# Routing, payload and attention rebuilt with folded value weights; the second shared expert whole in the last stage

## The chip, the cores and the metric

The kernel runs on one core of one Trainium2 chip. The metric is device time in microseconds (us) of one execution; lower is better. The engines of a core run their own queues in order and meet at semaphores: PE (TensorE), ACT (ScalarE), DVE (VectorE), POOL (GpSimd) and SP, which here only issues DMAs.

## The reference

The input is 16 sequences of 512 tokens of width 128. Three sublayers follow one another: a mixture-of-experts layer, attention, and the same mixture again. The layer norms have no weights.

```python
def ffn(x):                       # x: normalised tokens [8192, 128], E = 8, F = 256
    scores = x @ router           # two experts for each token, gate = sigmoid(score)
    r = x[None] * gates[:, :, None]             # gate 0 for experts that were not picked
    h = silu(einsum(r, w_in_e)) * einsum(r, w_swiglu_e)
    shared = (silu(x @ w_in_sh.T) * (x @ w_sw_sh.T)) @ w_out_sh.T
    return shared + einsum(h, w_out_e).sum(experts)
def attn(x):                      # D = 128, key tiles of 128, softmax inside each tile
    q, k, v = x @ Wq.T + bq, x @ Wk.T + bk, x @ Wv.T + bv
    w = softmax(einsum(q, k_tiles) / sqrt(D))
    out = einsum(w, v_tiles) / (w.sum() + 1e-6)
    return out @ Wo.T + bo
x = x + 0.5 * ffn(layernorm(x))
x = x + attn(layernorm(x))
x = x + 0.5 * ffn(layernorm(x))
```

## The kernel before

All tokens stay in SBUF in `X`. A block is four tiles of 128 tokens (one sequence), so there are 16 blocks. Six program blocks run one after the other, each closed by a meeting of all engines:

- **Preparation**: weights are loaded, turned and split into a high and a low part for one-pass matmuls.
- **Stage 1**, for each block: layer norm (`dve_norm`), transposes (`pe_route`), router scores, the two best experts (`dve_top`), the row of each pair in its expert's region (`pe_rank`, `dve_place`), the payload (token times gate, one copy for each pick, plus the result row: 129 words) and eight indirect DMAs by POOL that scatter it into the DRAM tensor `pairs` (`pool_scatter`, L599). Beside it runs the shared expert: `pe_shared_up` (12 matmuls of 512 columns), Silu, a product, `pe_shared_down` (16 matmul instructions), an addition into `X`. At the end `dve_table` builds the list of expert tiles, and `sp_pad` fills up each region.
- **Experts** (`experts`): 136 tiles of 128 rows are loaded from `pairs`, put through up, Silu, product, transposes and down, and scattered into `results`.
- **Attention**: the two result rows of each token are loaded and added to `X`; then norm, queries, keys, values, scores, softmax inside each key tile, `times_values`, the output projection with `Wo`, the residual, and the routing of the second mixture for the same block.
- **Experts** again, and a **last stage** with the second shared expert, the result rows and the stores.

Every engine's order is written out by hand: a `body` is unrolled over the blocks, and in it each engine works on several blocks at different steps (in stage 1 DVE takes the norm of block i+1, the top picks and the payload of block i, the addition of block i-1). An engine that meets a wait stands, with everything behind it in its queue. In stage 1 PE's order for one turn of the loop is: up(i), transposes(i+1), down(i-1), rank(i), score(i+1); the payload has two buffers, so DVE's `dve_payload` waits for the scatters of block i-2. In attention a block's place in its expert region follows four turns after its scores.

Of the kernel before, what the change touches and what calls it, by code (L numbers as in the profile page):

```python
# [21 lines left out]
class Steps:  # L30

    def __init__(self, eng, sem, n=0):
        self.eng, self.sem, self.base, self.n, self.last = eng, sem, 0, n, None

    def did(self, ins):
        ins.then_inc(self.sem, 1)
        self.n += 1  # L40
        self.last = None
        return ins

    def signals(self, ins, sem, count):

        ins.then_inc(sem, 1)
        self.last = sem, count

    def mark(self):
        return self.last or (self.sem, self.base + self.n)  # L50

    def settle(self):
        self.eng.wait_ge(*self.mark())

class At:

    def __init__(self, i, buf, uses, total):  # L60
        self.i, self.buf, self.uses = i, buf, uses
        self.live = not isinstance(i, int) or 0 <= i < total

def unrolled(total, ahead, behind, body, n=2):

    for i in range(-ahead, total + behind):
        body(lambda k: At(i + k, (i + k) % n, (i + k) // n, total))

def due(count):

    return not isinstance(count, int) or count > 0

def macaron(nc, batch, wq, bq, wk, bk, wv, bv, wo, bo, router, w_in_sh, w_out_sh, w_sw_sh,
# [13 lines left out]
    PARTS = 4  # L90
    SPAN = 2 * SLOTS
    DUMMY = 8
    assert NT - TOPK * T <= DUMMY
    ROW = D + 1
    PADS = TOPK * N
    SCALE = float(D) ** -0.5

# [6 lines left out]
    with ExitStack() as ctx:  # L104
        def sb(name, shape, dt=F32):
            return ctx.enter_context(nc.sbuf_tensor(name, shape, dt))
# [12 lines left out]
        XTH = sb("XTH", [P, 2, W], F32R)  # L119
        XTL = sb("XTL", [P, 2, W], F32R)  # L120
# [6 lines left out]
        WT4 = sb("WT4", [P, 4, D])  # L127
# [3 lines left out]
        bias_row = sb("bias_row", [1, 2, D])  # L131
        bias_parts = sb("bias_parts", [1, 2, 2, D], F32R)
        one_row = sb("one_row", [1, P], F32R)
# [4 lines left out]
        region = sb("region", [P, E])  # L138
        dest = sb("dest", [P, TOPK, T], I32)
        pad_rows = sb("pad_rows", [P, E, ROW])  # L140
        pad_at = sb("pad_at", [1, E], I32)
        next_row = sb("next_row", [P, E])
# [3 lines left out]
        tile_no = sb("tile_no", [1, NT])  # L146
        upto = sb("upto", [1, E, E])
        tile_i = sb("tile_i", [1, NT], I32)
        expert_of = sb("expert_of", [1, NT])
        packed = sb("packed", [1, NT])  # L150
        words_f = sb("words_f", [1, NT // SLOTS])
        words_of = sb("words_of", [1, NT // SLOTS], I32)
        places = sb("places", [1, SLOTS])
        row_of = sb("row_of", [1, NT], I32)
        tcnt = sb("tcnt", [1, 4, E])
# [4 lines left out]
        XN = sb("XN", [P, 2, BT, D])  # L160
        XT32 = sb("XT32", [P, 2, W])
        ST = sb("ST", [P, 2, BT, 6])
        MV = sb("MV", [P, 2, BT, 2])
        SD = sb("SD", [P, 2, BT])
        RST = sb("RST", [P, 2, BT])
# [4 lines left out]
        GATE = sb("GATE", [P, 2, BT, TOPK])  # L170
# [4 lines left out]
        POS = sb("POS", [P, 2, BT, TOPK], U32)  # L175
        PAY = sb("PAY", [P, 2, TOPK, BT, ROW])

        arena = sb("arena", [P, 3584])

        def view(at, *shape):
            size = 1
            for n in shape:
                size *= n
            v = arena[:, at:at + size]
            if len(shape) == 1:
                return v
            names = "abc"[:len(shape)]
            return v.rearrange(f"p ({' '.join(names)}) -> p {' '.join(names)}", **dict(zip(names, shape)))

        XS = view(0, SLOTS, ROW)
        YO = view(SLOTS * ROW, SLOTS, D)
# [50 lines left out]
        def tile_of(buf, t):  # L243
            return buf[:, t:t + 1, :] if isinstance(t, int) else buf[:, ds(t, 1), :]
# [1062 lines left out]
```

## Time and profile before

| | |
|---|---|
| median of 3 runs | 1099.53 us (1099.45 to 1236.46) |
| the profiled execution | 1100.7 us, of which the span from first to last instruction is 1098.9 us |
| mean granted TensorE clock | 0.920 of 2.4 GHz |
| busy share of the span | PE 83%, DVE 65%, ACT 58%, POOL 54% |
| share by stage | preparation 17.8, stage 1 192.4, experts 226.3, attention 341.4, experts 228.3, last stage 92.7 us |

A busy share is a mean over stages with different limits, so each stage is read by itself. Matmuls overlap and their ends are modelled: what a series of them takes is read from start to start.

### The profile page before, as it was taken

How to read it: one execution, taken by the hardware profiler on the slowest of the kernel's cores; microseconds unless marked ns; L12 is line 12 of the kernel's file. 1: busy time of each engine (PE TensorE's matmuls, PEld its weight loads, DVE VectorE, ACT ScalarE, POOL GpSimd, SP SyncE). 2: the span in 40 equal slices, each digit the busy share in tenths (PEclk: the TensorE clock that was granted, in tenths of full speed). 3: DMA queues.
4: the chain of work that ended last, by engine and by line, in shares of the span. 5: the costliest groups of instructions: out<-in, count | busy, mean ns of one | idle time of the engine just before them, and what ended most of it. 6: DMA issues, size and time to landing. Idle time of an engine off the chain costs nothing. (4 is left out here: it accounts for less than half of the span.)

```text
span 1098.9 us, 19732 instructions
## 1 busy us (share of the span) xinstructions
PE 912.3 (83%) x5226; PEld 695.8 (63%) x5226; DVE 713.5 (65%) x2690; ACT 634.1 (58%) x1836; POOL 590.0 (54%) x625
## 2 busy tenths in 40 slices
PE   3877685299999996689999999960599999996997
PEld 2667574288888885245555555540488887884886
DVE  3897775355555553467999999874255555553676
ACT  3766652155555654488888888840355655553332
POOL 1577777366656564200566666577356665664222
PEclk9898867599999998699999999985699999997999
DMA  7411111223323332201212210011132332222355
GB/s 211 132 52 53 52 52 49 63 81 86 85 84 87 84 86 72 77 29 30 66 52 73 66 57 32 30 44 58 54 87 84 86 85 83 83 83 71 116 155 152
DMA packets 114509, 84.59 MB, mean 77 GB/s; under 512 B 15202, under 2 KB 105444, under 8 KB 114404
## 3 DMA queue, kind: packets, MB, share of 16 engines
q1 hardware_dynamic: 95808, 47.89, 16.2%
q0 software_dynamic: 16896, 34.77, 9.4%
q8 instruction: 50, 0.82, 0.3%
q10 hardware_dynamic: 1700, 0.66, 0.3%
q14 instruction: 55, 0.45, 0.1%
HBM read 42.74 MB, written 40.51 MB: 76 GB/s over the span
## 5 line engine op out<-in xcount | busy, mean ns | idle before, releaser
L796 POOL DMA_INDIRECT results<-arena x272 | 262.6, 965 | 193.9 <-DVE arena L781 192.4
L599 POOL DMA_INDIRECT pairs<-PAY,POS x256 | 254.5, 994 | 131.2 <-issue 78.3
L775 DVE TENSOR_TENSOR H<-bank,SG 128x256 f32<-128x256 f32 x272 | 115.6, 425 | 118.6 <-ACT SG L822 116.9
L874 PEld LDWEIGHTS bank<-WOE,HT 128*128 128x128 f32 x1088 | 146.8, 191 | 49.7 <-issue 44.7
L874 PE MATMUL bank<-WOE,HT 128*128 x1088 | 171.6, 281 | 2.3 <-ACT HT L826 2.3
L822 ACT ACTIVATE SG<-bank 128x256 f32<-128x256 f32 x272 | 104.3, 383 | 91.9 <-PE bank L864 91.1
L826 ACT ACTIVATE HT<-bank 128x256 f32<-128x256 f32 x272 | 104.5, 384 | 83.4 <-PE bank L880 83.3
L786 DVE TENSOR_TENSOR XSL<-bank,XSH 128x128 fp32r<-128x128 f32 x272 | 79.4, 292 | 101.5 <-ACT XSH L830 101.5
L862 PE MATMUL bank<-WEH,XSL 128*128 x272 | 132.4, 487 | 2.5 <-DVE XSL L786 0.2
L885 PE MATMUL bank<-ident,arena 128*128 128x128 f32 x272 | 77.0, 283 | 62.5 <-DMA arena<-pairs 62.1
L830 ACT ACTIVATE XSH<-bank 128x128 fp32r<-128x128 f32 x272 | 74.2, 273 | 69.3 <-PE bank L885 69.3
L864 PE MATMUL bank<-WEH,XSH 128*128 x272 | 108.9, 401 | 0.0
L863 PE MATMUL bank<-WEL,XSH 128*128 x272 | 108.5, 399 | 0.0
L880 PE MATMUL bank<-ident,H 128*128 128x128 f32 x544 | 104.4, 274 | 0.0
L1050 ACT ACTIVATE big<-bank,NM 128x128 f32<-128x128 f32 x256 | 90.3, 378 | 20.9 <-DVE NM L948 20.7
L906 POOL TENSOR_TENSOR Y<-Y 128x512 f32<-128x512 f32 x32 | 42.1, 1317 | 111.2 <-DMA Y<-results 111.2
L885 PEld LDWEIGHTS bank<-ident,arena 128*128 128x128 f32 x272 | 38.7, 142 | 68.6 <-DMA arena<-pairs 67.9
L640 PE MATMUL bank<-WOS,arena 128*128 128x128 f32 x512 | 71.3, 299 | 10.7 <-DVE X L646 10.7
L781 DVE TENSOR_SCALAR arena<-bank 128x128 f32<-128x128 f32 x272 | 76.5, 281 | 4.5 <-PE bank L874 4.5
L640 PEld LDWEIGHTS bank<-WOS,arena 128*128 128x128 f32 x512 | 69.8, 216 | 12.5 <-issue 11.3
L1137 PE MATMUL bank<-arena,V 128*128 128x512 f32 x128 | 67.9, 615 | 8.7 <-ACT arena L1059 8.6
L615 PE MATMUL bank<-XTH,SHL 128*128 128x512 f32 x128 | 59.3, 463 | 12.5 <-DVE XTL L541 12.5
(154 smaller groups left out, 1820.6 us busy)
## 6 DMA issues: line engine op xcount, KB each, us to landing
arena<-pairs SPq DMA_DIRECT2D x272, 64.5 KB, 1.9
Y<-results SPq DMA_DIRECT2D x64, 256.0 KB, 3.2
results<-arena POOLq DMA_INDIRECT x272
X<-L_attn_batch SPq DMA_DIRECT2D x16, 256.0 KB, 3.0
pairs<-PAY,POS POOLq DMA_INDIRECT x256, 2.4
out<-X SPq DMA_DIRECT2D x16, 256.0 KB, 3.4
pairs<-pad_rows SPq DMA_DIRECT2D x16, 64.5 KB, 3.1
big<-L_ffn_w_in_eDF SPq DMA_DIRECT2D x1, 1024.0 KB, 5.7
```

What stands on the lines that cost most here:

```text
L599: pool.indirect_dma_start(pairs, bass.IndirectOffsetOnAxis(ap=POS[:, b.buf, j, c:c + 1], axis=0), PAY[:, b.buf, c, j, :], None).then_inc(s ...
L640: mm = pe.matmul(chunk(bank[6], j), SHH_T[:, b.buf, c * W + j * P:c * W + (j + 1) * P], WOS[:, c, :], start=(c == 0), stop=(c == FC - 1))
L775: st.signals(dve.tensor_tensor(H[:, t.buf % 2, :], bank[2 + t.buf % 2][:, F:2 * F], SG[:, t.buf % 2, :], ALU.mult), k["e_hid"], done + t.i ...
L796: pool.indirect_dma_start(results, bass.IndirectOffsetOnAxis(ap=XS[:, t.buf, D:D + 1].bitcast(U32), axis=0), YO[:, t.buf, :], None).then_i ...
L822: act.activation(SG[:, t.buf % 2, :], bank[2 + t.buf % 2][:, 0:F], ACT.Silu)\
L826: act.activation(HT[:, ld.buf % 2, :], bank[4 + ld.buf % 2][:, 0:F], ACT.Copy)\
L862: pe.matmul(ps, lo, WEH[:, ds(e * 2 * F, 2 * F)], start=True, stop=False)
L863: pe.matmul(ps, hi, WEL[:, ds(e * 2 * F, 2 * F)], start=False, stop=False)
L864: pe.matmul(ps, hi, WEH[:, ds(e * 2 * F, 2 * F)], start=False, stop=True)\
L874: mm = pe.matmul(bank[6 + od.buf % 2][:, 0:D], HT[:, od.buf % 2, c * P:(c + 1) * P], WOE[:, ds(e * FC * D + c * D, D)], start=(c == 0), st ...
L880: mm = pe.transpose(chunk(bank[4 + ld.buf % 2], c), H[:, ld.buf % 2, c * P:(c + 1) * P], ident[:, :])
L885: pe.transpose(bank[nx.buf % 2][:, 0:P], XS[:, nx.buf, 0:D], ident[:, :])\
```

## The change

Nearly every line of the kernel is new. What is computed is the same. In parts:

- **Preparation joins stage 1.** The first block's input is loaded alone and first, the others in larger groups; weights follow on SP's queue and are turned while the first blocks run.
- **The payload loses its gate.** A row of `pairs` has 130 words: normalised token, result row, gate. `norm` writes it straight into `PAY` (four buffers in stage 1, three in attention), ACT (stage 1) or POOL (attention) makes the second copy. The gate is applied by the experts: as the scale of the Silu and as the scalar of the product on DVE (`scalar_tensor_tensor`).
- **Stage 1's order is new** on every engine (below). Standard deviations are taken for groups of blocks, with five table switches of ACT in place of one in each turn.
- **Attention.** `Wo` is folded into the value weights once (`fold_weights`), and the two biases ride in a matmul with two rows, so the projection, its copy and three of four bias matmuls of a block fall away; `attend` takes the probabilities as the stationary operand, 16 products of 128 columns for a block in place of 4 of 512. The inverse deviation is `Exp(-0.5 Ln(var + eps))` and the gate `1 / (1 + Exp(-s))`, so all of ACT's functions come from one table. The normalisation moves from DVE to ACT, the addition of the result rows from DVE to POOL, the kept transposes are copied by ACT straight to `XTR`. Queries, keys and values have two buffers, and a block's place follows three turns after its scores.
- **Last stage.** Same order; the result rows have four buffers (were two), a store goes out three turns later (were two). `EARLY = 0`: none of the second shared expert is done earlier.

Core of the diff (added lines; stage 1: ACT, DVE, PE; experts: DVE, ACT; attention: POOL, DVE, ACT's deviation, PE):

```diff
+AT_DEST, AT_GATE = D, D + 1
+ROW = D + 2
...
+SENT = BT * TOPK * 16
+RB = 4
+AB = 3
...
+    def copies(b):
+        act.wait_ge(k["xt_turned"], b + 1)
+        if b >= RB:
+            act.wait_ge(k["xt_split"], b - RB + 1)
+        act.activation(XT1[:, b % RB, :], bank[0][:, :], ACT.Copy).then_inc(k["xt_copied"], 1)
+        if b >= RB:
+            act.wait_ge(k["up1"], b - RB + 1)
+        act.activation(XTH[:, b % RB, :], bank[0][:, :], ACT.Copy).then_inc(k["xt_high"], 1)
+        act.wait_ge(k["normed"], b + 1)
+        act.activation(PAY[:, b % RB, 1, :, 0:D], PAY[:, b % RB, 0, :, 0:D], ACT.Copy).then_inc(k["pay1"], 1)
...
+    for i in range(-2, NB + 2):
+        if 0 <= i + 1 < NB:
+            gate(i + 1)
+        if 0 <= i + 2 < NB:
+            copies(i + 2)
...
+        if 0 <= i - 1 < NB:
+            silu(i - 1, 0)
+            silu(i - 1, 1)
...
+    def norm(b):
+        if b in FIRST_OF:
+            inverse(FIRST_OF[b])
+        if b >= RB:
...
+        for j in range(BT):
+            t = BT * b + j
+            ins = dve.tensor_scalar(PAY[:, b % RB, 0, j:j + 1, 0:D], x_tile(b, j), MV[:, t, 0:1],
+                                    RST[:, t:t + 1], ALU.subtract, ALU.mult)
+        ins.then_inc(k["normed"], 1)
...
+    for i in range(-2, NB + 2):
+        if 0 <= i + 1 < NB:
...
+            dve_top(dve, st, i + 1)
+            dve_pick(dve, st, i + 1)
+            gate(i + 1)
+        if 0 <= i < NB:
+            low(i)
+        if 0 <= i + 1 < NB:
+            dve_place(dve, st, i + 1, (i + 1) % RB)
+        if 0 <= i + 2 < NB:
+            norm(i + 2)
+        if i == -2:
+            for b in range(1, GROUPS[1][1]):
+                moments(b)
+        if i == -1:
+            shared_weights()
+        if i == 0:
+            value_weights()
+        if 0 <= i - 1 < NB:
+            product(i - 1, 0)
+            product(i - 1, 1)
+        if 0 <= i - 2 < NB:
+            add(i - 2)
+        if GROUPS[1][1] <= i + 6 < NB:
+            moments(i + 6)
+        if 7 <= i < 11:
+            weights_low(i - 7)
...
+    def fold_weights():
+        pe.wait_ge(k["bias_loaded"], 6 * 16)
+        pe.wait_ge(k["prep_split"], 1)
+        pe.matmul(bank[5][:, 0:D], wqo[:, 2, :], WT[:, 2, :], start=True, stop=True)
+        pe.matmul(bank[5][0:2, D:2 * D], bv2[:, :], WT[:, 2, :], start=True, stop=True)\
+          .then_inc(k["prep_folded"], 1)
...
+    for i in range(-2, NB + 2):
+        if 0 <= i + 1 < NB:
+            if i + 1 == 0:
+                pe.wait_ge(k["prep_done"], 2)
+            pe_rank(pe, i + 1)
+        if 0 <= i + 2 < NB:
+            turn(i + 2)
+        if 0 <= i - 1 < NB:
+            up(i - 1, 0)
+        if 0 <= i + 2 < NB:
+            if i + 2 == 0:
+                pe.wait_ge(k["router_loaded"], 16)
+            pe_score(pe, i + 2, XT1[:, (i + 2) % RB, :])
+        if 0 <= i - 1 < NB:
+            up(i - 1, 1)
+        if 0 <= i - 2 < NB:
+            down(i - 2)
+        if i == -1:
+            turn_weights()
+        if i == 0:
+            fold_weights()
...
+        for i in range(-2, NT + 2):
+            if 0 <= i < NT:
+                dve.wait_ge(k["e_silu"], done + i + 1)
+                dve.scalar_tensor_tensor(out=H[:, i % 2, :], in0=bank[2 + i % 2][:, F:2 * F], scalar=gate(i),
+                                         in1=SG[:, i % 2, :], op0=ALU.mult, op1=ALU.mult)\
+                   .then_inc(k["e_hid"], 1)
...
+        for i in range(-2, NT + 1):
+            if 0 <= i < NT:
+                act.wait_ge(k["e_up"], done + i + 1)
+                act.activation(SG[:, i % 2, :], bank[2 + i % 2][:, 0:F], ACT.Silu, scale=gate(i))\
                    .then_inc(k["e_silu"], 1)
...
+    def total(b):
+        pool.wait_ge(y_loaded[b % 2], 32 * (b // 2 + 1))
+        pool.tensor_tensor(Y2[:, b % 2, 0, :, :], Y2[:, b % 2, 0, :, :], Y2[:, b % 2, 1, :, :], ALU.add)\
+            .then_inc(k["summed"], 1)
+    def added(b):
+        pool.wait_ge(k["summed"], b + 1)
+        pool.tensor_tensor(x_block(b), x_block(b), Y2[:, b % 2, 0, :, :], ALU.add)\
+            .then_inc(k["a_added"], 1)
+    def second(b):
+        pool.wait_ge(k["normed"], NB + b + 1)
+        pool.tensor_copy(PAY[:, b % AB, :, :, AT_DEST:AT_DEST + 1].bitcast(I32),
+                         dest[:, :, BT * b:BT * b + BT].unsqueeze(3))
+        pool.tensor_copy(PAY[:, b % AB, 1, :, 0:D], PAY[:, b % AB, 0, :, 0:D]).then_inc(k["pay1"], 1)
...
+    for i in range(-13, NB):
+        if 0 <= i + 12 < NB:
+            added(i + 12)
+        if 0 <= i < NB:
+            second(i)
+        if 0 <= i + 13 < NB:
+            total(i + 13)
+        if 0 <= i < NB:
+            scatter(i)
...
+    for i in range(-3, NB + 3):
+        if 0 <= i + 3 < NB:
+            moments_a(i + 3)
+        if 0 <= i - 1 < NB:
+            weigh(i - 1)
+            scale(i - 1, 0)
+        if 0 <= i < NB:
+            maximum(i, 1)
+        if 0 <= i - 3 < NB:
+            top(i - 3)
+            pick(i - 3)
+            gate(i - 3)
+        if 0 <= i < NB:
+            maximum(i, 2)
+        if 0 <= i - 3 < NB:
+            place(i - 3)
+        if 0 <= i - 1 < NB:
+            scale(i - 1, 1)
+        if 0 <= i - 2 < NB:
+            update(i - 2)
+            moments_r(i - 2)
+        if 0 <= i < NB:
+            maximum(i, 3)
+        if 0 <= i - 2 < NB:
+            norm(i - 2)
+        if 0 <= i + 3 < NB:
+            shift(i + 3)
+        if 0 <= i + 1 < NB:
+            maximum(i + 1, 0)
...
+    def deviation_a(b):
+        act.wait_ge(k["a_stats"], b + 1)
+        act.activation(LA[:, :], MA[:, b % 4, :, 1], ACT.Ln, bias=eps_c[:, :]).then_inc(k["a_log"], 1)
+        if b >= 4:
+            act.wait_ge(k["a_normed"], b - 3)
+        act.wait_ge(k["a_log"], b + 1)
+        act.activation(RA[:, b % 4, :], LA[:, :], ACT.Exp, scale=-0.5).then_inc(k["a_rstd"], 1)
...
+    def out_bias(b):
+        if b:
+            pe.wait_ge(k["updated"], b)
+        pe.matmul(bank[2][:, :].rearrange("p (j d) -> p j d", d=D), one2[:, :],
+                  bias2[:, 1:2, :].to_broadcast([2, BT, D]), start=True, stop=False)
+    def attend(b, a):
+        pe.wait_ge(k["v_ready"], b + 1)
+        pe.wait_ge(p_copied[a], b + 1)
+        for g in range(G):
+            mm = pe.matmul(chunk(bank[2], a), PT[:, a % 2, g * P:(g + 1) * P], V[:, b % 2, g, :],
+                           start=False, stop=(a == BT - 1 and g == G - 1))
...
+    for i in range(-2, NB + 3):
+        if 0 <= i < NB:
+            score(i, 2)
+        if 0 <= i + 2 < NB:
+            turn(i + 2)
+        if 0 <= i - 1 < NB:
+            turn_probs(i - 1, 0)
+        if 0 <= i - 3 < NB:
+            rank(i - 3)
+        if 0 <= i - 2 < NB:
+            attend(i - 2, 2)
+            attend(i - 2, 3)
+        if 0 <= i < NB:
+            value(i)
+            score(i, 3)
+        if 0 <= i - 1 < NB:
+            turn_probs(i - 1, 1)
+            out_bias(i - 1)
+            turn_probs(i - 1, 2)
+        if 0 <= i + 1 < NB:
+            score(i + 1, 0)
+        if 0 <= i - 1 < NB:
+            attend(i - 1, 0)
+        if 0 <= i - 2 < NB:
+            turn_kept(i - 2)
+        if 0 <= i + 1 < NB:
+            score(i + 1, 1)
+        if 0 <= i + 2 < NB:
+            query(i + 2)
+        if 0 <= i - 2 < NB:
+            route(i - 2)
+        if 0 <= i + 2 < NB:
+            key(i + 2)
+        if 0 <= i - 1 < NB:
+            turn_probs(i - 1, 3)
+            attend(i - 1, 1)
+    pe_shared(pe, 0, EARLY, KH, KL, HID)
+experts(1)
+with ExitStack() as mem, nc.Block() as block:
```

In attention ACT's loop for turn i is: copy_probs(i-2, 3), key(i+1), exps(i, 1), copy_probs(i-1, 0), exps(i, 2), value(i), deviation_r(i-2), deviation_a(i+3), exps(i, 3), copy_turned(i+2), copy_kept(i-2), copy_probs(i-1, 1), normalise(i+3), exps(i+1, 0), query(i+2), copy_probs(i-1, 2), gate(i-2).

## Rows read from the trace of the kernel before

**Rows 1.** Busy time of each engine by stage; first line: the columns.

```profile
core 0: us, PE busy (x) PEld busy (x) DVE busy (x) ACT busy (x) POOL busy (x), PEclk, DMA share, GB/s
17.80:210.20 192.40, 126.45 (x768) 110.56 (x768) 141.95 (x695) 107.45 (x211) 126.41 (x128) 0.81 0.24 74
210.20:436.50 226.30, 214.82 (x1360) 176.57 (x1360) 124.44 (x408) 127.85 (x408) 131.44 (x136) 0.98 0.29 81
436.50:777.90 341.40, 271.79 (x1280) 160.90 (x1280) 260.33 (x1091) 239.90 (x758) 174.39 (x176) 0.90 0.17 52
```

**Rows 2.** Timeline, POOL, stage 1: start, duration, instruction; first and last of 128.

```profile
36.94 1.17 POOL L599 DMA_INDIRECT pairs<-PAY,POS  x1 [25.67 <-DVE POS L590]
...
202.76 0.97 POOL L599 DMA_INDIRECT pairs<-PAY,POS  x1 [0.30 <-issue]
```

**Rows 3.** Timeline, DVE, one turn of stage 1.

```profile
101.40 0.37 DVE L504 BATCH_NORM_AGGREGATE MV<-ST 128x2 f32<-128x6 f32 x4
101.69 0.16 DVE L582 TENSOR_TENSOR RANK<-bank,next_row 128x32 f32<-128x32 f32 x1
...
102.35 0.68 DVE L646 SCALAR_TENSOR_TENSOR X<-bank,X 128x512 f32<-128x512 f32 x1
...
103.67 1.12 DVE L522 TENSOR_SCALAR XN<-X,MV,RST 128x128 f32<-128x128 f32 x4
104.70 0.18 DVE L547 COPY SC<-bank 128x32 f32<-128x32 f32 x1
...
106.27 0.19 DVE L562 TENSOR_TENSOR HOTB<-HOT 128x32 bf16<-128x32 f32 x1
...
108.17 0.86 DVE L498 BATCH_NORM_STATS2 ST<-X 128x6 f32<-128x128 f32 x4
```

**Rows 4.** Timeline, PE, two turns of stage 1, the second after a gap.

```profile
47.65 0.66 PE L443 MATMUL bank<-ident,XN 128*128 128x128 f32 x4 [2.41 <-DVE XN L522]
48.15 1.95 PE L640 MATMUL bank<-WOS,arena 128*128 128x128 f32 x16
...
50.14 1.04 PE L452 MATMUL bank<-RT,XT 128*128 128x8 f32 x8
51.12 0.50 PE L615 MATMUL bank<-XTH,SHL 128*128 128x512 f32 x1
...
53.79 0.39 PE L617 MATMUL bank<-XTH,SHH 128*128 128x512 f32 x1
...
84.39 1.11 PE L443 MATMUL bank<-ident,XN 128*128 128x128 f32 x4 [3.10 <-DVE XN L522]
85.30 2.85 PE L640 MATMUL bank<-WOS,arena 128*128 128x128 f32 x16
```

**Rows 5.** Timeline, end of stage 1: DVE's table, first and last instruction, and SP's next.

```profile
189.80 0.16 DVE L370 CAST pad_at<-next_row 1x8 int32<-1x8 f32 x1
...
198.65 0.17 DVE L416 COPY next_row<-region 128x8 f32<-128x8 f32 x1
...
210.20 4.54 SPq L812 DMA_DIRECT2D arena<-pairs  x8
```

**Rows 6.** Busy time by engine in one turn of attention; columns as Rows 1.

```profile
573.19:589.96 16.77, 16.32 (x81) 9.87 (x80) 15.73 (x68) 14.44 (x48) 10.85 (x12) 1.00 0.20 64
```

**Rows 7.** Timeline, PE, inside a turn of attention.

```profile
566.24 1.02 PE L1137 MATMUL bank<-arena,V 128*128 128x512 f32 x2
567.19 0.73 PE L1110 MATMUL bank<-bias_parts,one_row 1*128 1x512 f32 x2
567.85 1.16 PE L1187 MATMUL bank<-WT,arena 128*128 128x128 f32 x8
```

**Rows 8.** Timeline, attention: first maximum, last block's scaling.

```profile
453.84 0.69 DVE L948 TENSOR_REDUCE NM<-bank 128x4 f32<-128x512 f32 x1 [6.61 <-PE bank L1120]
...
715.27 2.50 DVE L987 TENSOR_TENSOR big<-big,R 128x512 f32<-128x512 f32 x4
```

**Rows 9.** Timeline, ACT: a table load in a turn of attention.

```profile
565.48 1.28 ACT L480 ACT_TABLE_LOAD   x1
```

More of the change, by code:

```diff
@@ L40, in did @@
         self.n += 1
-        self.last = None
         return ins
-    def signals(self, ins, sem, count):
-        ins.then_inc(sem, 1)
-        self.last = sem, count
     def mark(self):
-        return self.last or (self.sem, self.base + self.n)
+        return self.sem, self.n
     def settle(self):
[L53 to L73, printed above, removed]
+        self.eng.wait_ge(self.sem, self.n)
 def macaron(nc, batch, wq, bq, wk, bk, wv, bv, wo, bo, router, w_in_sh, w_out_sh, w_sw_sh,
@@ new lines, in dve_place @@
+        def dve_place(dve, st, n, buf):
+            dve.wait_ge(k["ranked"], n + 1)
+            st.did(dve.tensor_tensor(RANK[:, :, :], bank[1][:, 64:64 + BT * E].rearrange("p (j e) -> p j e", e=E),
+                                     next_row[:, :].unsqueeze(1).to_broadcast([P, BT, E]), ALU.add))
+            st.settle()
+            dve.tensor_tensor(next_row[:, :], bank[1][:, 64 + BT * E:64 + (BT + 1) * E], next_row[:, :], ALU.add)\
+                .then_inc(k["rank_taken"], 1)
+            st.did(dve.tensor_tensor(PICK[:, :, :, :], HOT[:, :, :, :],
+                                     RANK[:, :, :].unsqueeze(2).to_broadcast([P, BT, TOPK, E]), ALU.mult))
+            st.settle()
+            with nc.allow_low_precision(reason="row numbers: whole, below 2^24"):
+                dve.tensor_reduce(POS[:, buf, :, :], PICK[:, :, :, :], AXX, ALU.add).then_inc(k["placed"], 1)
@@ new lines, in experts, with gate @@
+        def experts(ffn):
+            done = NT * ffn
+            with ExitStack() as mem, nc.Block() as block:
+                XS = sb(f"XS{ffn}", [P, SLOTS, ROW], mem=mem)
+                YO = sb(f"YO{ffn}", [P, SLOTS, D], mem=mem)
+                XSH = sb(f"XSH{ffn}", [P, 2, P], F32R, mem=mem)
+                XSL = sb(f"XSL{ffn}", [P, 2, P], F32R, mem=mem)
+                SG = sb(f"SG{ffn}", [P, 2, F], mem=mem)
+                H = sb(f"H{ffn}", [P, 2, F], mem=mem)
+                HT = sb(f"HT{ffn}", [P, 2, F], mem=mem)
+                def gate(i):
+                    return XS[:, i % SLOTS, AT_GATE:AT_GATE + 1]
@@ L805, in _ @@
                     rows = [sp.alloc_register(f"row{ffn}_{i}") for i in range(SLOTS)]
[L806 removed]
+                    for r in range(NW):
                         sp.reg_load(rows, row_of[0:1, r * SLOTS:(r + 1) * SLOTS])
@@ new lines, in top, with pick, gate @@
+                def top(b):
+                    dve_top(dve, st, NB + b)
+                def pick(b):
+                    dve_pick(dve, st, NB + b)
+                def gate(b):
+                    dve.wait_ge(k["gate_raw"], NB + b + 1)
+                    st.did(dve.tensor_scalar(GE[:, b % 2, :, :], GE[:, b % 2, :, :], 1.0, None, ALU.add))
+                    st.settle()
+                    dve.reciprocal(PAY[:, b % AB, :, :, AT_GATE:AT_GATE + 1],
+                                   GE[:, b % 2, :, :].rearrange("p j c -> p c j").unsqueeze(3)).then_inc(k["gated"], 1)
```

1525 lines of the change are left out of this document (723 added, 802 removed).

## The prediction

> **What bounds the kernel now.** I read the stage windows first, then one turn of each loop on each engine, then the ends of the stages. The windows show four different limits [rows 1]. In stage 1 no engine is full: POOL is busy 126 of 192 us, DVE 142, PE 126, and the granted clock is 0.81. The timeline says what sets its pace. The first scatter starts at 36.94, the last ends at 203.73, and there are 128: 1.30 us each, 10.4 for a block's eight [rows 2]. POOL stands still for nothing but the issue of the next one, and DVE's payload stands two blocks behind it. So stage 1 is bound by POOL, and DVE and PE have slack in each turn. The experts are PE's: 214.8 of 226.3 us [rows 1]. In attention a full turn takes 16.77 us, with PE busy 16.32, DVE 15.73, ACT 14.44 [rows 6]: PE bounds it, DVE is close.
>
> **The change, stage 1.** What counts here is the order, since each engine runs its queue in order. In the new loop, turn i of DVE is: top, pick, gate (i+1), low (i), place (i+1), norm (i+2), product (i-1), add (i-2), moments (i+6). Turn i of PE is: rank (i+1), transposes (i+2), first up half (i-1), score (i+2), second up half, down (i-2). Follow what waits. PE's transposes wait for norm (i+2), which stands behind DVE's top and place; behind them in PE's queue stand both up halves and down, though their own data was ready. DVE's add waits for down, the last item of PE's turn, and behind the add stand the moments and the whole next turn. So nearly nothing overlaps: DVE's front, then PE's burst, then DVE's end. Its price at full clock:
>
> DVE's front is top and pick 1.76 (104.70 to 106.46), gate about 0.2 (two copies of 8 columns, as the 0.18 copy, overlapped), low about 0.6 (as the 0.68 addition over 512 columns), place 0.66 (101.69 to 102.35) and norm 1.12 [rows 3]: 4.3. PE's rank lies inside it and is short (49.93 to 50.14, from down's end to score's start).
> PE's burst is transposes 0.50 (turn to down, 48.15 less 47.65 in that turn), 12 up matmuls at (53.79 - 51.12)/11 = 0.243, so 2.9, score 0.98 (50.14 to 51.12) and down 1.78 to the next start, 1.95 by its own duration [rows 4]: 6.1 to 6.3. ACT's copy of the transposed tokens is covered by the first up half, its Silu and DVE's product of each half by what follows.
> DVE's end is the add 0.68 and the moments, 0.86 + 0.37 [rows 3]: 1.9, or 0.7 once the moments are done (from turn 10).
> Sum: 4.3 + 6.2 + 1.9 = 12.4, without moments 11.2. POOL needs 10.4, so it is no longer the bound; four payload buffers only let it wait for DVE.
>
> The clock comes on top. PE now stands 4.3 + 1.9 = 6.2 us in each turn, broken only by the rank. Before, after a gap of 2.41 us PE's transposes took 0.50 to the next start, full speed (2.4 GHz); a gap of 3.10 us was followed by transposes of 1.11 and a down of 2.85 where 1.95 is the length at full clock [rows 4]: about 1.4 lost, and the ups after it ran at full length again. The bounds are nothing (the rank keeps the clock) and all of the burst at half speed, about +5. I take 1.9, near the row, a little more since the gap is twice as long: 14.3 with moments, 13.1 without. The splitting of the expert weights, now four pieces of 1,024 columns in turns 7 to 10, adds about 2 x 0.6 = 1.2 to each (as the 512-column addition), on the path, since DVE's turn is.
>
> Now the timeline. Preparation no longer goes ahead of the stage: the first scatter can start some 16 us earlier, at most the 17.8 us of preparation [rows 1, 2]; I take 21. Three turns follow whose DVE queue also holds the turned, split and folded weights, each with a wait on a DMA or on PE; I give them 12.4 each although they lack parts of the loop: 58. Then turns 2 to 6 at 14.3, 7 to 9 at 15.5, turn 10 at 14.3, 11 to 13 at 13.1: 71.5 + 46.5 + 14.3 + 39.3 = 171.6, so 229.6. The last four turns have less and less in them, about 9.4 + 4.7 + 4.6 + 1.9, ending at 250.2. Behind the last add stands the table, 9.0 us (189.80 to 198.82), and from its end to the experts' first load it is 11.4 (pads, scatter's end, the meeting) [rows 5]: 270.6. Before it was 210.2: **+60**. With no clock loss it is 15 x 1.9 less and some of the tail: about +33; with all of each burst at half speed about +100. The weights' DMAs, now behind the input on SP's queue, are needed at turn 6, some 100 us later; the input of blocks 4 to 7 stands behind the small weights, a wait I leave inside the first 58.
>
> **Experts and last stage.** In the experts the gate becomes the scale of a Silu and the scalar of a product: same instructions, same sizes. PE has 214.8 of 226.3, DVE 124, ACT 128 [rows 1]: hidden. Were PE's cover gone, an expert tile has 1.66 us on PE and 0.9 on DVE, so there is still slack. The last stage's order is the same and its chain PE, Silu, product, PE does not touch the result rows: 0 for both.
>
> **Attention.** Gone from PE's turn: the projection (8 instructions, 1.16) and two bias pairs in net (0.66, 567.19 to 567.85). `attend` in 16 products of 128 columns is fp32, so about 32 instructions at the 1.16/8 = 0.14 of the projection's: 4.5, where four pairs at 0.95 (566.24 to 567.19) made 3.8 [rows 7]: +0.7. So 16.32 - 1.16 - 0.66 + 0.7 = 15.2 of PE [rows 6]. DVE loses the normalisation and the additions, by the rows of stage 1 some 2.2 us [rows 3]; ACT loses two table loads of 1.28 [rows 9] and gains the normalisation, about even; POOL at 10.85 gains two block additions and a copy, at most 14. All stay under PE. The cross waits (each probability tile goes PE, ACT, PE) leave some idle time, as the 0.45 of now; I take 15.6. The bounds are 15.2 and the old 16.8. The lead-in is longer, since each block's addition makes one more pass through POOL in front: the first maximum was 17.3 us into the stage [rows 8]; I take 21.8, and full turns from 59, after three part turns of 9, 13 and 15. Thirteen full turns make 203: 262. Behind the last block's scaling (715.27, 279 into the stage) stood 62.6 us of turns and scatters [rows 1, 8]; the place now follows three turns after the scores, one turn fewer, so the tail is about 62.6 - 16.8 = 46, some 4 less for its shorter turns: 304 in all, against 341.4 [rows 1]. That is **-37** (-15 with 16.8 and a longer lead-in, -46 with 15.2).
>
> **Sum.** The profiled span is 1098.9 and stands 0.6 under the median 1099.5. 1098.9 + 60 - 37 = 1122; with the 0.6, **1123 us**.
>
> **Rivals.** *Stage 1 stays POOL's* (other side). If DVE's and PE's parts overlap by 2 us or more, so that a turn costs at most 10.4, the scatters run back to back from 21: 21 + 167 = 188, the last ending some 6 before the next stage as before: about 195, so -15 - 37: 1047. For it: the payload's 2 us are off DVE and the first scatter is early. Against: the sum of 12.4 holds without a clock loss, and the in-order queues show no place for 2 us of overlap. It decides at 10.4.
> *No clock loss*: +33 - 37, so about 1096, no change. For it: before, turns with gaps of 2.4 us started at 0.50 for the transposes [rows 4]; against: the 3.10 gap did not, and this one is twice that.
> *The whole burst at half speed*: +100 - 37, about 1163. For it: the gap and the burst are equally long, PE works half the time. The Trainium skill, "TensorE: Matmul & The Clock Gate", section "HAM oscillation — how this bites in real kernels", describes a loop in which idle time in each round makes every burst begin at the lower clock; the row of 3.10 us agrees, and for how long into a burst of 6 us no row here shows.
> *Attention keeps its pace*: DVE's maxima, ACT's exponentials and PE wait for one another; DVE and PE stand within 0.6 of each other now [rows 6]. At 16.8 for 13 turns it is +16: 1139.
> *Tables in attention are loaded all the same*: if Ln and Exp take turns in the table, four loads of 1.28 a turn [rows 9] lift ACT from 13.4 to 18.5 and it becomes the bound: 16 x 2.9 = +46, 1169. The Trainium skill, "ScalarE: Activation LUTs", section "Table sets: the hidden batching unit", says one set holds both Ln and Exp; by that the loads vanish. No row here shows Ln.
>
> **How the numbers follow.** Main case 0.44, its own range 1105 to 1140 (clock loss 0.9 to 3, attention -28 to -42). POOL-bound 0.16, no clock loss 0.11, half speed 0.10, attention's pace 0.15, tables 0.04. A change of 2%, 22 us, is about what a measurement of this kernel tells from none: 1077.5 and 1121.5 are the borders. Faster: POOL-bound and a little, 0.17. The main case is cut by the upper border, 0.24 above and 0.20 below; with the rivals above it 0.53 slower, and 0.30 the same. The range leaves out the POOL-bound case and the tables, 0.20: 1088 to 1163.
>
> **What would show it.** Right: in stage 1, gaps on POOL between blocks with DVE's `POS` as their releaser; DVE's add waiting for PE; PE's transposes waiting for the norm after some 4 to 6 us; scatter blocks 13 to 14.5 us apart; a granted clock under 0.81; a first scatter near 21 and a stage end near 270; attention turns of 15.6 with PE 15.2 and no table load. Wrong: scatters back to back in stage 1, or attention turns with ACT or POOL full, or experts that slow down with the pointer scale.

## The result and the profile after

The changed kernel takes 1117.5 us (median of 9 runs), the kernel before 1099.0 on the same chips (10 runs): ratio 1.016, 95% interval 1.013 to 1.019. It is slower, by less than 2%. One run of each kernel was over 4% longer than its others (1164.0, at a granted clock of 0.79, and 1236.5), and the ratio leaves both out. The profiled execution took 1111.8 us, its span is 1110.0, against 1098.9 before: 11.1 more, to be found below. Busy time of each engine by stage, in the columns of [rows 1]: stage 1 with its preparation, experts, attention, experts, last stage.

```profile
0.00:269.87 269.87, 143.57 (x781) 123.45 (x781) 133.40 (x633) 66.91 (x118) 130.35 (x161) 0.78 0.22 66
269.87:499.56 229.69, 217.50 (x1360) 178.03 (x1360) 132.51 (x408) 140.43 (x408) 131.47 (x136) 0.98 0.29 80
499.56:788.63 289.07, 242.57 (x1504) 175.08 (x1504) 225.30 (x883) 210.78 (x801) 186.59 (x192) 0.93 0.20 62
788.63:1017.10 228.47, 216.21 (x1360) 177.78 (x1360) 132.53 (x408) 141.59 (x409) 131.49 (x136) 0.97 0.29 80
1017.10:1110.00 92.90, 81.10 (x448) 68.39 (x448) 55.68 (x80) 27.54 (x48) 22.69 (x16) 0.94 0.48 136
```

Stage 1 ends at 269.87 in place of 210.20: +59.7. The first experts take 229.7 (226.3): +3.4. Attention takes 289.1 (341.4): -52.3. The second experts and the last stage together differ by 0.4. In sum +11.1. So a large gain and a larger loss stand behind a change of 1.6%.

**Stage 1: POOL now waits.** POOL's timeline, where [rows 2] had scatters back to back: the first of the stage and the first of three later blocks (in brackets the idle time before it, and what ended it).

```profile
18.52 1.15 POOL L246 DMA_INDIRECT pairs<-PAY,POS  x1 [12.93 <-DVE POS L238]
...
87.33 1.05 POOL L246 DMA_INDIRECT pairs<-PAY,POS  x1 [3.95 <-DVE POS L238]
...
101.10 1.06 POOL L246 DMA_INDIRECT pairs<-PAY,POS  x1 [3.82 <-DVE POS L238]
...
115.28 0.97 POOL L246 DMA_INDIRECT pairs<-PAY,POS  x1 [4.22 <-DVE POS L238]
```

The first comes 18 us earlier than before, but a block now takes 13.8 to 14.2 here (12.7 to 17.4 in the whole stage), and POOL stands some 4 us of it. All 16 blocks are released by DVE's `POS`. DVE's timeline over one turn, to be set beside [rows 3]: one-hot (end of top and pick), norm, the two products, add, moments.

```profile
98.67 0.19 DVE L225 TENSOR_TENSOR HOTB<-HOT 128x32 bf16<-128x32 f32 x1
...
100.22 1.11 DVE L487 TENSOR_SCALAR PAY<-X,MV,RST 128x128 f32<-128x128 f32 x4
105.62 0.69 DVE L508 TENSOR_TENSOR HID<-bank,SSG 128x512 f32<-128x512 f32 x1 [4.30 <-ACT SSG L436]
107.92 0.69 DVE L508 TENSOR_TENSOR HID<-bank,SSG 128x512 f32<-128x512 f32 x1 [1.60 <-ACT SSG L436]
109.07 0.69 DVE L513 SCALAR_TENSOR_TENSOR X<-bank,X 128x512 f32<-128x512 f32 x1 [0.46 <-PE bank L611]
109.68 0.86 DVE L467 BATCH_NORM_STATS2 ST<-X 128x6 f32<-128x128 f32 x4
110.58 0.38 DVE L471 BATCH_NORM_AGGREGATE MV<-ST 128x2 f32<-128x6 f32 x4
```

DVE stands 4.30 + 1.60 + 0.46 in the turn, each time for PE's burst or what follows it. And PE, in the same turn and the next (L184 rank, L195 transposes, L599 first of an up, L611 down; compare [rows 4]):

```profile
98.92 0.21 PE L184 MATMUL bank<-HOTB,before 128*128 128x32 bf16 x1 [3.62 <-DVE HOTB L225]
...
101.47 1.09 PE L195 MATMUL bank<-ident,PAY 128*128 128x128 f32 x4 [2.17 <-DVE PAY L487]
102.21 0.78 PE L599 MATMUL bank<-XTH,SHL 128*128 128x512 f32 x1
...
107.09 1.95 PE L611 MATMUL bank<-WOS,HID 128*128 128x128 f32 x16
112.66 0.21 PE L184 MATMUL bank<-HOTB,before 128*128 128x32 bf16 x1 [3.62 <-DVE HOTB L225]
...
115.94 1.09 PE L195 MATMUL bank<-ident,PAY 128*128 128x128 f32 x4 [2.91 <-DVE PAY L487]
116.68 0.78 PE L599 MATMUL bank<-XTH,SHL 128*128 128x512 f32 x1
...
123.65 2.65 PE L611 MATMUL bank<-WOS,HID 128*128 128x128 f32 x16
```

Each engine's wait is the other's work: a ring. The burst, from transposes to the end of down, is 7.57 in the first of these turns (101.47 to 109.04) and 10.36 in the second (115.94 to 126.30). There transposes, ups and score have the length of half speed, 1.2 GHz, to the last, and the down, 2.65 where it takes 1.95 at 2.4 GHz, has it in part; in the first burst the clock is back after the first up half.

**Attention: PE alone.** One turn in mid stage, in the columns of [rows 6]:

```profile
632.01:646.63 14.62, 14.62 (x95) 10.81 (x94) 12.77 (x56) 13.01 (x52) 8.70 (x10) 1.00 0.12 38
```

PE stands for nothing; DVE went from 15.73 to 12.77, ACT from 14.44 to 13.01, and ACT loads one table in the whole stage. What each part of the change to attention is worth was not run apart.

### The profile page after: what moved, and what is told of

The parts are those of the page before. It is cut to its first block and busy times, and to the rows that moved or that the text cites. A ratio compares the mean times of both kernels' runs of the same rounds, so it can differ in the third digit from the quotient of the medians.

```text
span 1110.0 us, 20425 instructions
## 1 busy us (share of the span) xinstructions
PE 901.0 (81%) x5453; PEld 722.7 (65%) x5453; DVE 679.4 (61%) x2412; ACT 587.3 (53%) x1784; POOL 602.6 (54%) x641
## 5 line engine op out<-in xcount | busy, mean ns | idle before, releaser
L756 POOL DMA_INDIRECT results<-YO,XS x272 | 263.0, 967 | 215.8 <-DVE YO L744 211.7
L736 DVE SCALAR_TENSOR_TENSOR H<-bank,XS,SG 128x256 f32<-128x256 f32 x272 | 131.6, 484 | 146.9 <-ACT SG L778 145.6
L778 ACT ACTIVATE SG<-bank,XS 128x256 f32<-128x256 f32 x272 | 129.1, 475 | 95.7 <-PE bank L818 95.7
L840 PE MATMUL bank<-ident,XS 128*128 128x128 f32 x272 | 77.3, 284 | 43.2 <-DMA XS<-pairs 42.6
L1096 ACT ACTIVATE PR<-bank,NM 128x128 f32<-128x128 f32 x256 | 91.0, 383 | 2.3 <-DVE NM L941 2.3
L744 DVE TENSOR_SCALAR YO<-bank 128x128 f32<-128x128 f32 x272 | 76.4, 281 | 4.2 <-PE bank L828 4.2
L840 PEld LDWEIGHTS bank<-ident,XS 128*128 128x128 f32 x272 | 38.8, 143 | 49.0 <-DMA XS<-pairs 46.7
L834 PEld LDWEIGHTS bank<-ident,H 128*128 128x128 f32 x544 | 69.0, 142 | 0.7 <-DVE H L736 0.6
L1210 PE MATMUL bank<-KT,QT 128*128 128x512 f32 x128 | 66.2, 600 | 2.0 <-ACT PR L1096 1.9
L195 PE MATMUL bank<-ident,PAY 128*128 128x128 f32 x128 | 27.5, 355 | 48.4 <-DVE PAY L487 43.1
L1234 PEld LDWEIGHTS bank<-V,PT 128*128 128x128 f32 x512 | 62.0, 192 | 6.7 <-issue 6.7
```

The lines of the kernel that those rows point to most:

```text
L736: dve.scalar_tensor_tensor(out=H[:, i % 2, :], in0=bank[2 + i % 2][:, F:2 * F], scalar=gate(i), in1=SG[:, i % 2, :], op0=ALU.mult, op1=ALU ...
L756: pool.indirect_dma_start(results, bass.IndirectOffsetOnAxis(ap=XS[:, u, AT_DEST:AT_DEST + 1].bitcast(U32), axis=0), YO[:, u, :], None).th ...
L778: act.activation(SG[:, i % 2, :], bank[2 + i % 2][:, 0:F], ACT.Silu, scale=gate(i))\
L834: mm = pe.transpose(chunk(bank[4 + (i - 1) % 2], c), H[:, (i - 1) % 2, c * P:(c + 1) * P], ident[:, :])
L840: pe.transpose(bank[i % 2][:, 0:P], XS[:, u, 0:D], ident[:, :]).then_inc(k["xs_turned"], 1)
L1096: ins = act.activation(PR[:, b % 2, a, g * P:(g + 1) * P], chunk(bank[4 + a % 2], g), ACT.Exp, bias=NM[:, b % 2, a, g:g + 1], accum_out=SU ...
```

## The experiments

The theory (A): stage 1 is a ring of in-order queues. PE's ready work (ups, down) stands behind transposes that wait for DVE's norm, and DVE's next turn stands behind an add that waits for PE's down. Rivals: (B) the low clock at the start of each burst makes the turn long, the order matters little; (C) the payload, the scatters or POOL set the turn. The medians below are set against the kernel before on the same chip (1097.5, 1102.1 and 1103.3 in the three groups); the changed kernel stands at a ratio of 1.016.

### Both orders changed

PE does its ready work first, and ACT takes its two Silu ahead of the copies that wait for the transposes (here and below, the order of a loop is written short):

```diff
 PE, turn i:
+  up(i - 1, 0)
   rank(i + 1)
+  up(i - 1, 1)
   turn(i + 2)
-  up(i - 1, 0)
-  score(i + 2)
-  up(i - 1, 1)
   down(i - 2)
+  score(i + 2)
 ACT, turn i:
   gate(i + 1)
+  silu(i - 1, 0); silu(i - 1, 1)
   copies(i + 2)
-  silu(i - 1, 0); silu(i - 1, 1)
```

> Stage 1 alone: PE's turn becomes first up half (i-1), rank (i+1), second up half, transposes (i+2), down (i-2), score (i+2), and ACT takes its two Silu ahead of the copies. Nothing else moves. Theory A (order: PE's ready work stands behind transposes that wait for DVE's norm, and DVE's add behind PE's down): up halves now run under DVE's front of 4.3, so a turn of DVE falls from 12.4 at full clock to 8.9, under the 10.3 of a block's eight scatters; POOL sets the pace again. Scatters of the third block at 45.5 as now, then 13 blocks at 10.3 and the table: stage 1 ends at 205 to 212 in place of 270, the span at 1045 to 1052. Theory B (the low clock at the start of each burst is what makes the turn long): the order helps little, turns of 12.5 or more, the span over 1085.

Measured: 1037.1 us, ratio 0.947 (0.943 to 0.952), span 1035.0. Stage 1 ends at 197.45, sooner than the 205 to 212 expected: DVE ran ahead of POOL and had its table done at 182.75, before the last scatter's end at 192.21, where the forecast had put the table behind the scatters. PE's timeline in one turn (up, transposes, down), then POOL's beside it:

```profile
106.32 0.48 PE L599 MATMUL bank<-XTH,SHL 128*128 128x512 f32 x1
...
108.66 0.63 PE L195 MATMUL bank<-ident,PAY 128*128 128x128 f32 x4 [0.70 <-DVE PAY L487]
109.12 1.95 PE L611 MATMUL bank<-WOS,HID 128*128 128x128 f32 x16
```

```profile
105.52 0.96 POOL L246 DMA_INDIRECT pairs<-PAY,POS  x1 [0.30 <-issue]
106.79 0.97 POOL L246 DMA_INDIRECT pairs<-PAY,POS  x1 [0.30 <-issue]
```

PE waits 0.70 for the norm in place of 2.17 to 2.91, its matmuls take the time of 2.4 GHz, and POOL scatters back to back again. In the early turns PE's transposes stand 8.6 us apart, near the 8.9 worked out. C falls: rows of 130 words and four buffers scatter at the old pace. B, as the main cause, falls too, though the clock came back along with the order.

### PE's order alone

The same without ACT's part.

> Stage 1 alone: PE's order as in the run with both orders, but ACT keeps its copies, which wait for the transposes, ahead of its two Silu. If PE's order alone was the cause: the stage ends near 197 and the span is near 1035. If the ring is closed again through ACT (norm, transposes, three copies of 0.6, 0.6 and 1.3, Silu, DVE's products, add, moments): a turn of 4.3 + 0.5 + 2.5 + 1.2 + 1.4 + 0.7 + 1.25, about 11 to 12, DVE waiting for ACT's Silu, the stage's end at 222 to 240 and the span at 1062 to 1080.

Measured: 1057.6, ratio 0.960 (0.958 to 0.961); stage 1 ends at 212.75. Between both forecasts: PE's order alone brings 57 us of the 72 that both bring to stage 1, and a wait moves to ACT. DVE's products and ACT's copies and Silu in one turn:

```profile
110.13 0.60 ACT L422 ACTIVATE XTR<-bank 128x512 f32<-128x512 f32 x1 [3.95 <-PE bank L195]
110.62 0.59 ACT L425 ACTIVATE XTH<-bank 128x512 fp32r<-128x512 f32 x1
111.10 0.64 ACT L427 ACTIVATE PAY<-PAY 128x512 f32<-128x512 f32 x1
111.62 1.08 ACT L436 ACTIVATE SSG<-bank 128x512 f32<-128x512 f32 x2
```

```profile
112.25 1.29 DVE L508 TENSOR_TENSOR HID<-bank,SSG 128x512 f32<-128x512 f32 x2 [2.93 <-ACT SSG L436]
```

The up's data was long there; the Silu stands behind the copies, DVE's products 2.93 behind the Silu. The ring is closed through ACT, with 10.1 a turn (the products one turn earlier start at 102.12), so close to POOL's pace, and above it where the four weight pieces (1.2 each) are added. The copy of the payload was taken at 1.3 in the forecast and measures 0.64. POOL's last scatter ends only 3.5 later than with both orders (195.72 for 192.21); the rest of the 15 us between the two runs is DVE's last add and table, which now end behind the scatters.

### The moments moved

DVE takes the moments where it waits for PE, not behind the add:

```diff
                     if i == 0:
                         value_weights()
+                    if GROUPS[1][1] <= i + 6 < NB:
+                        moments(i + 6)
...
-                    if GROUPS[1][1] <= i + 6 < NB:
-                        moments(i + 6)
```

> Stage 1 alone: DVE takes moments (i+6) between norm and the products, where it waits for PE, and no longer behind the add. Theory A (DVE and PE follow one another in a ring, and all that stands behind the add lengthens it): 1.25 less in each of ten turns, -12.5, the span near 1097. If PE's clock also gains from the shorter idle time, up to 10 more. Theory C (POOL or the scatter's landing sets the turn): no change, 1110.

Measured: 1098.9, ratio 1.001 (0.999 to 1.003), span 1102.2. Stage 1 ends at 257.67, 12.2 earlier: the ten times 1.25 forecast. The span shows 7.8 of them, since attention took 3.0 more in this execution than in that of the changed kernel, and the experts 1.7. What stands behind the add is on the path; the same move inside both orders, below, brings nothing.

### The clock alone

PE gets extra matmuls of a constant into an unused bank, in turns 2 to 14, ahead of its rank and behind it. Two sizes:

```diff
+                def keep(n):
+                    for j in range(n):
+                        pe.matmul(chunk(bank[7], j % BT), ident[:, :], ident[:, :], start=True, stop=True)
 PE, turn i:
+  keep(24)      # second run: 12
   rank(i + 1)
+  keep(14)      # second run: 8
   turn(i + 2)
```

> Stage 1 alone: PE gets 24 extra 128-column matmuls of a constant into an unused bank before its rank and 14 behind it, about 2.6 and 1.5 us at full clock, both inside its idle time of 3.6 and 2.2 to 2.9 in each of turns 2 to 14. If the low clock at the burst's start costs 1.4 to 2.9 in each of 13 turns, the span falls by 15 to 35, to 1075 to 1095, with turns of 12.4 and 11.2 and ups at 0.23 from the first on. If the clock costs nothing on the chain, the span stays at 1110, or grows where the extra matmuls outlast the idle time.

Measured: 1112.6, ratio 1.0145; turns of 14.69, all alike. A miss of my own making: a 128-column fp32 matmul is two instructions (the group has x48 for 24), so the extra work took 5.4 and 3.2 us, outlasted the idle time and set the turn itself. The run tells nothing of the clock's price; the next was sized from its rows.

> As the run with 24 and 14 extra matmuls, whose 5.4 and 3.2 us outlasted PE's idle time and set a turn of 14.69, but with 12 and 8: by the same rows 2.7 and 1.8 us, inside idle times of 3.6 and 2.2 to 2.9. If the low clock costs 1.4 to 2.9 in each of 13 turns: turns of 12.4, 11.2 without moments, every up at 0.23, the stage's end at 245 to 255 and the span at 1085 to 1095. If the clock costs the chain nothing: turns of 13.8 to 17 as in the changed kernel, span 1110 to 1116.

Measured: 1091.2, ratio 0.990 (0.986 to 0.993), span 1089.7; stage 1 ends at 242.60, 27.3 earlier, with a granted clock of 0.97. PE in one turn (L641 are the extra matmuls):

```profile
95.02 0.19 PE L184 MATMUL bank<-HOTB,before 128*128 128x32 bf16 x1 [0.95 <-DVE HOTB L225]
...
97.57 0.63 PE L195 MATMUL bank<-ident,PAY 128*128 128x128 f32 x4 [0.30 <-DVE PAY L487]
97.95 0.48 PE L599 MATMUL bank<-XTH,SHL 128*128 128x512 f32 x1
...
101.70 1.95 PE L611 MATMUL bank<-WOS,HID 128*128 128x128 f32 x16
```

The burst is 6.08 (97.57 to 103.65) where it was 7.57 and 10.36, and the first blocks follow at 12.26 to 12.69, the 12.4 of the prediction. So a steady clock without the order brings 27 of the 72 us that both orders win, and the order brings the other 45 on top of it: B was a part, not the cause. Counted the other way round the shares are not known: no run has the new order at the low clock.

### The ring opened at another place

DVE's add one turn later, behind the norm, with the moments; PE and ACT as in the changed kernel:

```diff
+                for i in range(-2, NB + 3):
 DVE, turn i:
   norm(i + 2)
+  add(i - 3); moments(i + 6)
   product(i - 1, 0); product(i - 1, 1)
-  add(i - 2); moments(i + 6)
```

> Stage 1 alone, and only DVE's order: add (i-3) and moments (i+6) stand right behind norm (i+2), PE and ACT as in the changed kernel. If the ring is what counts, it is opened at PE's down: a turn is DVE's front 4.3, transposes 0.5, ups and score 3.9, Silu and the second product 1.3, so 10.0 at full clock, next to POOL's 10.3; down runs under DVE's next front. The stage ends at 200 to 220 and the span is at 1040 to 1060. If PE's transposes standing ahead of the ups are the whole cause, whatever DVE does with its add: no better than the earlier moments alone, 1097 or more.

Measured: 1099.9, ratio 0.997 (0.994 to 0.999); stage 1 ends at 251.35. That is next to the moments alone, as the second forecast had it, but PE's rows show another reason than the forecast's:

```profile
110.38 0.19 PE L184 MATMUL bank<-HOTB,before 128*128 128x32 bf16 x1 [0.58 <-DVE HOTB L225]
...
114.19 1.09 PE L195 MATMUL bank<-ident,PAY 128*128 128x128 f32 x4 [3.46 <-DVE PAY L487]
114.93 0.78 PE L599 MATMUL bank<-XTH,SHL 128*128 128x512 f32 x1
...
121.48 0.63 PE L601 MATMUL bank<-XTH,SHH 128*128 128x512 f32 x1
```

The wait ahead of the rank is nearly gone, 0.58 in place of 3.62: the ring is open at down. But now every matmul up to 121.48 has the length of half speed: transposes, ups and score take 7.7 in place of 4.2. Turns with such a burst and nothing else in them take 13.55; there are seven such bursts among the twelve of the stage, four in the changed kernel. One burst had no slow matmul, and its turn can be read from rank to rank:

```profile
193.39 0.19 PE L184 MATMUL bank<-HOTB,before 128*128 128x32 bf16 x1 [1.10 <-DVE HOTB L225]
...
195.94 0.63 PE L195 MATMUL bank<-ident,PAY 128*128 128x128 f32 x4 [2.19 <-DVE PAY L487]
...
203.35 0.19 PE L184 MATMUL bank<-HOTB,before 128*128 128x32 bf16 x1 [1.30 <-DVE HOTB L225]
```

It took 9.96, the 10.0 of the first forecast; the turns on either side of it took 13.55. So the ring was opened as worked out, and the low clock took 3.6 of each such turn. To see what the stage gives with the clock held up, the same with 12 extra matmuls behind the rank:

> The run with DVE's add and moments behind the norm (turns of 13.5 to 15 with every up at half speed, 0.43) plus 12 extra matmuls of a constant on PE between rank and transposes in turns 2 to 14, 2.7 us at full clock inside an idle time of 3.5. If the opened ring was right and only the low clock took its gain: ups at 0.23, turns near POOL's 10.3, stage 1 ends at 200 to 215 and the span is at 1038 to 1055. If the ring is still closed elsewhere (ACT's order, the second product): turns of 12 or more, span 1075 to 1100.

Measured: 1078.2, ratio 0.980 (0.976 to 0.984), span 1072.9; stage 1 ends at 229.45, its clock 0.95. Between both forecasts. From 60.16 to 103.25 POOL takes four blocks in 43.1, nearly back to back; PE's turns there are mostly 10.35: the 9.96, and 0.4 by which the extra matmuls outlast DVE's norm. The next five blocks take 11.1 to 13.1. In two of those turns the piece of the weights had lengthened PE's wait to 2.4 and the extra matmuls themselves fell to half speed, 4.5 in place of 2.9. So most of what the late add lacked was the clock; that the 14 us above the 215 forecast for stage 1 come from these turns alone is argued, not shown.

### Attention: what bounds it, and what its table is worth

One query matmul for each block is done twice, in the same place:

> Attention alone: each block's query matmul (two instructions, 0.95 us) is done twice into the same bank. If PE alone sets the turn of 14.6 us there, each of 16 turns grows by 0.95: +13 to +15, the span near 1124. If the turn is set by the waits between DVE's maxima and ACT's exponentials (DVE 14 and ACT 14.3 of 16 us busy), PE has room for it: +0 to +5.

Measured: 1125.1, ratio 1.026 (1.023 to 1.029); attention takes 299.6, +10.5, and its full turns 15.48 in place of 14.62. PE sets them; ACT and DVE had room. A little less than forecast: a full turn grew by 0.86 where I had taken 0.95, and three turns early in the stage (15.5, 16.6, 15.4) did not grow: those are bound otherwise.

One more Silu of a single column on ACT in each turn:

```diff
+                    if 0 <= i < NB:
+                        act.activation(spare2[:, i:i + 1], eps_c[:, :], ACT.Silu)
```

> Attention alone: ACT does one more Silu of a single column in each of 16 turns, whose result is not used, so that its table is loaded and the old one again: 2 x 1.28 + 0.2 on ACT in each turn. ACT is busy 13.1 of a turn of 14.6. If the loads would have cost what ACT then lacks: 15.9, a turn 1.3 longer, +15 to +21, the span at 1125 to 1135. If ACT has slack enough (PE alone bounds): +0 to +4.

Measured: 1235.3, ratio 1.121 (1.118 to 1.124). Far outside both: turns of 23.9. ACT's timeline shows six loads in most turns, not two; here the four around the deviations:

```profile
605.72 1.28 ACT L1112 ACT_TABLE_LOAD   x1
607.01 0.30 ACT L1112 ACTIVATE LR<-MR,eps_c 128x4 f32<-128x4 f32 x1
607.33 1.28 ACT L1116 ACT_TABLE_LOAD   x1
608.62 0.20 ACT L1116 ACTIVATE RR<-LR 128x4 f32<-128x4 f32 x1
608.85 1.28 ACT L1049 ACT_TABLE_LOAD   x1
610.14 0.30 ACT L1049 ACTIVATE LA<-MA,eps_c 128x4 f32<-128x4 f32 x1
610.52 1.28 ACT L1053 ACT_TABLE_LOAD   x1
```

```diff
-                act.preload_act_table_set("natural_log_exp_and_others")
```

> Attention alone: the one line by which ACT loads the table that holds both Ln and Exp is left out; no instruction is added. The run with one more Silu in each turn had six loads in it, as Exp and Ln were then served by different tables. If that holds without the Silu too: four loads of 1.28 in each turn, ACT at 13.1 + 5.1 = 18.2, turns of 18 to 19, attention 50 to 75 longer, the span at 1160 to 1185. If the loads came from the Silu alone: two loads in the stage at most, no change, 1110 to 1116.

Measured: 1205.7, ratio 1.092 (1.088 to 1.096). Attention takes 375.4, +86, with four loads in each of 16 turns and turns of 20.48. The first theory holds, but the price is higher than the 18 to 19 a turn of the forecast: ACT's own time had been worked out as 18.2, and most of the 2.3 beyond it is ACT standing for PE, 2.0 in a turn (the longest 1.3, for the turned probabilities). One of the four, over the stage, with count, busy us and mean ns:

```profile
L1113 ACT ACT_TABLE_LOAD x16 | 20.5, 1283 | 1.0
```

The Trainium skill, "ScalarE: Activation LUTs", section "Table sets: the hidden batching unit", says that one set serves Ln and Exp with a single load; the trace agrees where that set is loaded by name (one load in 289 us) and differs where it isn't (64 loads).

### The best of it

Both orders and the moved moments; then the same with two blocks of the second shared expert at attention's end (`EARLY = 2`):

> Stage 1: both orders of the run with PE's ups and ACT's Silu first, and DVE's moments between norm and products too. There POOL already scatters back to back at 1.28, so a shorter turn of DVE must bring nothing: 1033 to 1038. If DVE's end still set the pace anywhere but in the first turns, 5 to 10 less.

> The same, and blocks 0 and 1 of the second shared expert at the end of attention, behind DVE's table, where PE, ACT and DVE wait some 9 us for the pads and the scatters. The last stage loses two of sixteen blocks, 2 x 5.0; attention grows by what does not fit into the 9 us, 0 to 5. Sum: 5 to 10 less than the same without it, 1025 to 1031. If the meeting of the engines waits for both blocks in full: no gain.

Measured: 1045.9, ratio 0.948 (0.946 to 0.950), and 1043.8, ratio 0.946 (0.944 to 0.948); the kernel before was at 1103.3 on that chip. The moments bring nothing once POOL bounds: 0.948 beside 0.947 for the orders alone (1045.9 is above the 1033 to 1038 forecast, but on this chip the kernel before also takes 5.8 more than where the orders were measured). With two early blocks, the last stage takes 82.7 in place of 92.9, attention 297.9 in place of 291.4, a gain of 3.7 between them where 5 to 10 were forecast; the medians differ by 2.1, which the comparison does not resolve. All versions with both orders beat the kernel before by 5%, and so the changed one by 6 to 7%.

## Why the prediction was right, point by point

The forecast was 1123 us in a range of 1088 to 1163; 1117.5 was measured, and the main case held, within its own range of 1105 to 1140. That the total is as near as 5.5 is in part luck: the profiled execution, whose stages are set against the forecast here, was 12 under the forecast span (1110.0 for 1122), 15 from attention less 4 from the other stages, and the median lies 5.7 above that execution.

- **The ring in stage 1** was named with its waits, and each was there: DVE behind PE's burst, PE's rank and transposes behind DVE, POOL behind `POS`. The run with both orders shows that it was the cause, since undoing it alone brings the stage to 197.45. The size of a turn at full clock, 12.4, is measured at 12.26 to 12.69 in the run with a steady clock.
- **The clock's 1.9 for a turn.** Turn by turn it was not one number: in eight of twelve turns the burst loses 1.4 to 2.1 (7.57 less 6.08 in the first turn shown), in four about 4 (10.36 in the second). The term was too small: over the twelve turns the bursts lost 29 us, where the forecast's timeline holds 12 x 1.9 = 23 (its "15 x 1.9" counts three turns to which it gave no loss). The steady-clock run agrees: 27.3, although its first turn with extra matmuls took 1.7 more than in the changed kernel. What the row of [rows 4] could not tell is how long into a burst the low level would last; nor does the gap's length tell it, on which the forecast leaned. In the trace of before, the longest gap ahead of transposes was followed by transposes at full speed and then by a slow down:

```profile
96.05 0.66 PE L443 MATMUL bank<-ident,XN 128*128 128x128 f32 x4 [3.96 <-DVE XN L522]
96.54 2.82 PE L640 MATMUL bank<-WOS,arena 128*128 128x128 f32 x16
```

- **Start and end of stage 1.** First scatter 18.5 (21 forecast), start of turn 2 at 54.6 (58), end of turn 13 at 232.4 (229.6), last add done at 253.5 (250.2), table 8.1 (9.0), from there to the experts 8.3 (11.4; POOL's scatters had ended at 246.7 here): 269.87 for 270.6. Here too errors cancel: the twelve turns took 6 more, as much as the clock's term was short, and what lies ahead of them and behind them 7 less.
- **Attention, -37 for -52.3**, is the mis-sized term. The turn was put at 15.6 and is 14.62: PE's own work had been taken as 15.2 and 0.4 of idle time added. `attend` was priced at 4.5, 0.7 more than what it replaced; from start to start its 32 instructions take 3.74, no more than the 3.72 of the four pairs, and no idle time is left. By the forecast's own marks the full turns begin 51.7 into the stage (59; the first maximum at 18.8 for 21.8, and shorter part turns), the stretch from there to the start of the last scaling takes 196.8 (203; the three early turns of 15.4 to 16.6 took 3.6 of what the shorter turn gave), and the tail 40.6 (42): 7.3, 6.2 and 1.4 of the 15 missing.
- **Experts and last stage at 0**: +0.2 in each of the last two blocks, +3.4 in the first experts. The first experts took 226.9 to 234.8 in the executions of the experiments, so the 3.4 is within the scatter of the new code; but all of these lie above the 226.3 of the one trace of before, and a cost of a few us, put at 0, is not ruled out.
- **Rivals.** POOL-bound in stage 1 (1047) was worked out rightly, but it needed the order of the later run (1037 there). No turn was without clock loss, and none at half speed throughout (put at +5): four came near it, at about +4. Attention keeping its pace fell. Tables loaded all the same had a chance of 0.04 and a price of 46: the mechanism is real, kept off by one line of the new kernel that the prediction did not weigh, and costs 86.

## What to carry to other kernels

Write down, for one turn of a loop with in-order queues, which wait stands first on each engine and what ready work stands behind it; where two engines each hold ready work behind a wait for the other, the turn is the sum of both, and it is mended by putting the ready work ahead of the wait on every engine of the ring (PE alone won 57 of 72 us, with ACT it was all of them). A wait that is removed need not turn into time won: with the late add, matmuls at the lower clock took most of it, so read the length of a matmul with the wait ahead of it. And a gain off the chain is none: the moments were worth 12 us in the ring and nothing once POOL set the pace.

## What the runs showed of the hardware

- In stage 1 of the changed kernel PE stood 2.45 to 4.76 us ahead of a rank and 2.17 to 2.92 behind it, and each of the twelve bursts that followed began at half speed, 1.2 GHz: eight left it after about half of their work (7.4 to 8.1 us in all, 6.08 at 2.4 GHz), four only in the down (9.8 to 10.4). The length of the waits does not sort them: 2.46 and 2.20 stand before a burst of 9.80, 2.45 and 2.19 before one of 7.68. With about 4.9 us of matmuls put into that time the bursts stayed at 2.4 GHz. What decides between half a burst and nearly a whole one is not settled.
- A table load on ACT is 1.28 us, but one function of another set cost six loads in most turns: once the joint set was evicted, a load stood ahead of each Ln and each first Exp behind it. Leaving out the line that loads the joint set cost 64 loads and 86 us, about 1.35 us for each.
